# Re-drawing the static order in which four engines alternate between two batches of a decoder kernel

**Profiler page.** One profiled execution on the slowest core, in us unless ns is written; L12 is line 12 of the kernel. 1 busy time (PEld: TensorE's weight loads), 2 busy tenths in 40 slices (PEclk: granted clock), 3 DMA queues, 4 the chain that ended last, 5 costly groups with the idle time before them and its releaser, 6 DMA issues.

```text
span 480.0 us, 5912 instructions
## 1 busy us (share of the span) xinstructions
PE 399.5 (83%) x2048; PEld 311.5 (65%) x2048; DVE 346.2 (72%) x590; ACT 251.5 (52%) x510; POOL 182.6 (38%) x211
## 2 busy tenths in 40 slices
PE   3558997955968789999999998588797789999994
PEld 3436886743746576787777776366585656886683
DVE  2499969898999986472478468998599896654530
ACT  4322437344354347477852688502766535765647
POOL 4601446125353843253150342434734414730103
PEclk9969999877789789999999999795899899999998
DMA  5994100010000000000100001000000000000002
GB/s 144 253 261 126 45 0 1 2 44 1 1 0 0 1 0 1 1 2 0 43 2 1 0 2 44 0 2 1 1 0 0 0 3 1 0 1 0 1 0 89
DMA packets 17372, 12.90 MB, mean 27 GB/s; under 512 B 6759, under 2 KB 16320, under 8 KB 17344
## 3 DMA queue, kind: packets, MB, share of 16 engines
q1 hardware_dynamic: 16880, 12.32, 8.4%
q10 hardware_dynamic: 144, 0.20, 0.8%
q0 software_dynamic: 320, 0.02, 0.0%
HBM read 10.23 MB, written 2.10 MB: 26 GB/s over the span
## 4 chain that ended last, share of the span: by engine, by line
PE 46%; DVE 34%; ACT 9%; issue 4%; DMA 2%; POOL 2%; SPq 1%; POOLq 0%; ACTq 0%; DVEq 0%
PE bank L640 7%; PE bank L605 7%; PE bank L621 6%; PE bank L767 4%; PE bank L749 4%; PE bank L587 4%; DVE arena L1429 3%; PE bank L671 3%; DVE arena L1432 3%; DVE pad L1397 3%; DVE colmax L1406 3%; DVE arena L1458 3%; DVE arena L1353 3%; PE bank L738 2%; DVE pad L1401 2%
## 5 line engine op out<-in xcount | busy, mean ns | idle before, releaser
L1023 POOL TENSOR_TENSOR rstd<-vareps,halfneg 128x2 f32<-128x2 f32 x48 | 33.7, 703 | 159.5 <-ACT xn L847 78.4
L1471 DVE TENSOR_REDUCE smax<-bank 128x8 f32<-128x512 f32 x32 | 22.0, 687 | 37.0 <-PE bank L749 36.7
L621 PE MATMUL bank<-W_out_sb,arena 128*128 128x256 f32 x128 | 35.3, 432 | 6.9 <-ACT arena L960 6.9
L621 PEld LDWEIGHTS bank<-W_out_sb,arena 128*128 128x128 f32 x128 | 26.9, 217 | 13.2 <-ACT arena L960 6.9
L749 PE MATMUL bank<-kbd,arena 128*128 128x512 f32 x64 | 34.4, 619 | 0.1
L1458 DVE SCALAR_TENSOR_TENSOR arena<-pad,acs,arena 128x512 f32<-128x512 f32 x32 | 30.4, 953 | 5.6 <-POOL arena L1106 5.3
L587 PE MATMUL bank<-eye_sb,xn 128*128 128x128 f32 x128 | 22.0, 302 | 12.9 <-POOL xn L1031 9.7
L767 PEld LDWEIGHTS bank<-vbd,arena 128*128 128x128 f32 x256 | 31.3, 192 | 1.6 <-DVE arena L1485 1.2
L767 PE MATMUL bank<-vbd,arena 128*128 128x34 f32 x256 | 31.6, 270 | 0.5 <-DVE arena L1485 0.3
L1406 DVE TENSOR_REDUCE colmax<-arena 128x512 f32<-128x2048 f32 x8 | 30.1, 3766 | 2.4 <-ACT arena L937 2.2
L932 ACT ACTIVATE pad<-bank,fc,fcs 128x512 f32<-128x512 f32 x32 | 24.6, 771 | 12.5 <-PE bank L697 12.3
(11 more groups left out here) (206 smaller groups left out, 1082.6 us busy)
## 6 DMA issues: line engine op xcount, KB each, us to landing
xin<-in_x_dram SPq DMA_DIRECT2D x4, 512.0 KB, 3.8
arena<-in_L_ffn_w_dram SPq DMA_DIRECT2D x2, 1024.0 KB, 7.4
out_dram<-arena SPq DMA_DIRECT2D x8, 256.0 KB, 2.2
pad<-in_L_attn_W_in_dram SPq DMA_DIRECT2D x2, 512.0 KB, 8.1
arena<-in_L_attn_w_in_dram SPq DMA_DIRECT2D x2, 256.0 KB, 4.5
arena<-in_L_xattn_W_dram SPq DMA_DIRECT2D x1, 512.0 KB, 3.9
W_out_sb<-in_L_attn_W_out_dram SPq DMA_DIRECT2D x1, 512.0 KB, 5.7
arena<-in_dft_dram SPq DMA_DIRECT2D x2, 256.0 KB, 5.4
```

The costliest lines, as they stand in the source:

```text
L621: last = pe.matmul(p[tt // 2][:, tt % 2 * D:(tt % 2 + 1) * D], lhs[:, k, tt * P:(tt + 1) * P], weights[:, k, :], start=row is None and k = ...
L1023: done(pool.tensor_tensor(rstd[s][:, 2 * h:2 * h + 2], vareps[s][:, 2 * h:2 * h + 2], halfneg[:, 0:2], ALU.pow), "rstd", s)
```

**Old kernel.**

| quantity | before |
|---|---|
| median of three runs (lowest to highest) | 482.64 us (481.3 to 486.24) |
| the profiled execution, its own time / its span | 481.83 us / 480.0 us |
| mean granted clock of TensorE in it | 0.926 |
| busy: TensorE matmul / weight load | 399.5 us (83%) / 311.5 us (65%) |
| busy: VectorE / ScalarE / GpSimd | 346.2 us (72%) / 251.5 us (52%) / 182.6 us (38%) |

**Computes.**

```python
x = ln(x + L0_attn(x))    # long convolution over time with a learned filter, gates, output projection
x = ln(x + L0_xattn(x, ctx))   # W1 x plus a row of the context's mean
x = ln(x + L0_ffn(x))     # ternary weights, quantised activations, depthwise conv of 3 taps, silu
x = ln(x + L1_attn(x))    # gated projection, depthwise conv of 4 taps, silu, projection
x = ln(x + L1_xattn(x, ctx))   # 16-head softmax attention over 64 context positions
x = ln(x + L1_ffn(x))     # a product with a sparse spectrum, folded into one 256 x 256 matrix
```

**Change tried.**

```diff
@@ -100,25 +100,25 @@
 
 MERGE = {
     "pe":
-        "100100101010100100101111111111010001100101101110011000011111111100111001001010001101100000000011"
-        "010010111101100000001000100011100000011000001111001001100011111010001111001001011011110110000011"
-        "110100101111101000100110101111010111101011000001000111001111110100001100001000110000101110111100"
-        "00000010100001011111101001110010000101111101111111101111111001111011111110111110",
+        "100010101001100010101111111111100001100101101110100000111111111100111000000001111101010000000011"
+        "011000111101100000100001000011000001011000001100101011100101110010101111010000111011111010000011"
+        "111000011111101000110001101111010111101011000001000111101011011100001100100000110001100011110011"
+        "00000001000100111111111001001100010011110101111111101111111001111011111110011111",
     "act":
-        "010001010000011011110100000001100011011110010010000110001001101111101111111111011000001110110100"
-        "010000000000000000100110011100101100010011001110110111001110010110101001000011001010001100111100"
-        "011001001011001100110000110001110111010010110101101111111100011000111111011100100100010110101000"
-        "00100000000010010011111110001110111111001011111010111111101110110001101111101111110001111",
+        "000101010000101011110000000101100110011011010010001100000110101111101111111111010001001111010100"
+        "010000000000000010000111001100100001001110010111101111010111001001010110000011000011001100111100"
+        "001011001010101100110000101001111101100111100010101111111101010000111111011100001011001001101000"
+        "01000000000000100111111001011111111011001110111011101111111100110011001111111111010010111",
     "dve":
-        "000100001100001110010101111100110000010111110010000001110000111101010011011101001111101010100000"
-        "111010110101000100110100101000000110111111101101010100101010010011101101111111111001000000000100"
-        "000110101101111110110011111100101001110000011110000100000001011100001000100000000001100001111000"
-        "101110010111000101000111101001000000000011111111111111110101010010100101100101010111111111110101"
-        "001100110111001000000110111111111100101011111111011100000100110110101001111111100110111000000101"
-        "1111001000001000101011111101101101111110110111010000011100110100",
+        "000100001100001110001011111011010001001011010000011001110000111101010011011011001111111000100000"
+        "111010101010100000001010101100110010111111111001010100101010100011110101111111111000010000000001"
+        "001000110111110111110011111100101001110000011101000100000001011100001000100000000001100001111010"
+        "100110010110100010101110110000010000000111111011111111110100100011110001010101010111111111110000"
+        "110101101010100110000011111111111100110011111110111100000000000000000000000000000000000000000000"
+        "0000001111111111111111111111111111111111111111111111111111111111",
     "pool":
-        "000000110000100000010111011111111110111010000010000000010001110000111111111111111111000000000000"
-        "0000000000111100111111110001011101001011111001000000000000111111111111111111111100001111000111",
+        "000000110000000000111111110111101111011010000000100000010001110000111111111111111111000000000000"
+        "0000000000101111011111110000111101010111100001000100000000111111111111111111111100001111000111",
 }
 
 
```

**Predicted.** VectorE or TensorE was taken to bound each stage; of 44 us of their idle time, 37 us outside the last stretch, a tenth would be recovered: 482.6 - 3.7 = 479 us, 8 in 10 between 470 and 488.

**After the run.** Run time went up by 0.95%.

| | before | after |
|---|---|---|
| median (lowest to highest) of 18 runs each | 482.37 us (480.56 to 486.24) | 486.88 us (485.07 to 490.56) |
| ratio after / before, 95% interval | | 1.0095 [1.0077, 1.0112] |
| the profiled execution, its own time / its span | 481.83 us / 480.0 us | 487.3 us / 485.3 us |
| mean granted clock in it | 0.926 | 0.927 |

A forecast was written before the change was run, and what follows sets the result against it.

The forecast's parts named there:

- The step that failed: Mainly 60 to 120 and 300 to 420 us: a tenth of 37 us idle time of the bounding engine recovered, 3.7 us.
- within 1% of the time before: Whole kernel: time nearly unchanged, chance 0.41, against 0.37 for faster and 0.22 for slower by over 1%.
- the middle: Whole kernel: the predicted time of 479 us, 3.7 us below the 482.6 us taken for the kernel before.
- The way to the other side: In-order queues: steps ahead of their input hold ready work, two holds of 2 to 3 us per round, about 492 us.
- no work changes: All engines: the same instructions are issued, only the order in which the two slots alternate in each queue differs.
- the run of zeros and ones at the end of the VectorE table: VectorE table's end: no effect, as slot 1's last 11 steps run alone and remaining characters call a finished program.
- The bounds of the stages: VectorE busier at 60 to 180 and 300 to 360 us, TensorE at 180 to 300 and the end, level 360 to 420.

**Why the new order is slower, and where the prediction failed.**

**The main cause.** The kernel went from 482.37 to 486.88 us, ratio 1.0095 [1.0077, 1.0112]. The whole loss sits in 33 of the 139 groups of swaps, 16 at 175 to 220 us and 17 at 336 to 376 us: with these 33 in the old order and all others new the kernel took 482.63 us, ratio 0.9998 [0.9979, 1.0016]. The heaviest of them are five groups (one of TensorE, one of VectorE, one of ScalarE, two of GpSimd) where batches 2 and 3 hand over at 338 to 344 us: with those five new and the other 28 old the kernel took 486.08 us, ratio 1.0072, so they cost 0.7%, give or take 0.3%, about 3.6 us. The five with the other 28 left new were not tried, so this price holds with the 28 old. The new order there puts batch 2's work behind batch 3's on three in-order queues at once. On GpSimd the reciprocal deviation of batch 2's layer norm runs behind batch 3's, which first waits 0.72 us for ScalarE. On VectorE an instruction of 0.14 us that needs it (L1278, the shift of the layer norm) runs 3.1 us after its input is there (345.28 against 342.18 us), behind batch 3's quantisation; in the kernel before it ran at once. And TensorE, with batch 3's transposes at the head of its queue, is idle for 3.94 us in one piece, where it idled 0.56 and 2.26 us with work in between. That the five groups cost the time is shown by putting them back; which of the four engines' swaps counts most is not.

**The step that failed** is the guess that a tenth of the 37 us of idle time of the bounding engine is recovered, 3.7 us, mainly at 60 to 120 and 300 to 420 us, because an order drawn for late matmuls should help where the granted clock is 0.83 to 0.97. Nothing in the rows told the sign. Over the six stretches from 60 to 420 us that idle time grew from 36.7 to 41.4 us: instead of 3.7 us less it was 4.7 us more, about the 4.5 us by which the kernel is slower. From 300 to 420 us alone it grew from 18.6 to 22.9 us. From 60 to 120 us it fell from 9.0 to 7.6 us, but from 120 to 180 us it rose from 2.6 to 4.5 us. The new order was 1.4 us ahead at 154 to 171 us; but with the new order up to 175 us alone the kernel took 482.87 us, 0.9998 [0.9976, 1.0020]. In the trace of the full change the lead goes at the next stage, where the 16 matmuls of the query projection take 4.85 instead of 3.67 us at half clock; in that of the new order up to 175 us alone they take 3.62 us, so this part differs by execution. The time lies inside the range of 470 to 488 us, and within 1% of the time before, which was held likeliest (0.41); what failed is the sign of the middle and its reason.

**The way to the other side was told rightly and sized wrongly.** It was that a step set ahead of its input holds the other slot's ready work, two holds of 2 to 3 us in each round, 492 us. Holds are what the trace shows, but most of their length replaces waits that were there already: TensorE's idle time at the hand-over rises from 0.56 + 2.26 + 0.18 = 3.00 to 3.94 us, and the kernel, which was 2.1 us late when it came to the hand-over, is 2.9 us late behind it. Two smaller costs go with it. With 344 to 376 us alone in the new order the kernel took 484.59 us, 1.0039 [1.0012, 1.0066]: VectorE waits 0.59 and 0.57 us for steps of batch 2's convolution on GpSimd. Ahead of the second wait lies a hold on ScalarE, where a step of batch 3 waits 2.73 us for VectorE with a scaled copy of batch 2 behind it (0.72 us of work), whose input from VectorE is there 4.5 us before it runs. With 175 to 220 us alone in the new order it took 483.79 us, 1.0031 [1.0010, 1.0052]: there TensorE bounds in the kernel before, and with batch 1's steps set behind batch 0's attention the chain that ended last leaves it for VectorE and GpSimd from 204.5 to 216.5 us. That this makes the 0.31% is argued, not shown: in that execution the 0.7 us lost there are made up by 350 us.

**Parts don't add.** The hand-over added only 0.09% to the old order (1.0048 with 336 to 376 us new, 1.0039 with 344 to 376 us) and 0.7% to the new one, each give or take 0.3%; the difference of 0.65% is clear of its own interval, 0.5%, but not by much. Taking back 28 costly groups but not the hand-over returned 0.23% of the 0.95%, give or take 0.3%; taking back all 33 returned all. So the part that weighed most in the new order was hardly seen when parts were tried alone.

**What stays open** is how the 0.9 us at the hand-over become some 3.6 us at the end. In the two executions profiled with only the 28 other groups old and with the five of the hand-over old as well, spans 485.5 and 481.6 us, the same steps stand 1.1 us apart before the hand-over, where the order is the same, 1.7 us at 377 us, 2.2 us at 391 us and 3.9 us from 437 us on. The last 1.7 us are a query projection whose 16 matmuls took 4.83 us at half clock with the hand-over new and 3.62 us with it old, and what stands about it; from 379 to 391 us the granted clock was 0.72 and 1.00. This makes the clock a candidate: idle TensorE at the hand-over, and matmuls at half clock on the bounding engine behind it. The mean clock of the executions fits that in this pair (0.919 to 0.930 in ten, 0.932 to 0.939 in twelve; between the middles, 0.926 and 0.935, lie about 0.009 x 2 x 483 us = 9 us more at half clock), but not in the full change: with all groups new, three executions at 0.939 took 486.05 to 486.77 us, and with the 33 groups old four at 0.939 took 481.62 to 484.75 us; and in the trace of the full change the query projection at that place (436 to 440 us) took 3.62 us too. So the mean clock alone does not carry the loss. No run held the clock fixed with the order changed, and the carrier is not shown.

**What held.** That no work changes: the same 2048 matmuls, 398.6 against 399.5 us of busy TensorE. That the run of zeros and ones at the end of the VectorE table is without effect: with it new the kernel that has only the 33 groups old runs at 0.9998. The bounds of the stages hold for the kernel before; with the swaps of 175 to 220 us new, though, the chain leaves TensorE for a time in a stage that TensorE bounded, so a bound read before a re-ordering need not hold after it. The swaps at 220 to 275 us, in another stage bounded by TensorE, alone gave 0.9990 [0.9977, 1.0003].

**What to carry to other kernels.**

In statically interleaved in-order queues, look for short instructions whose result the other engines wait for (here a shift of 0.14 us and a scaled copy of 0.72 us), and keep them ahead of any chain of the other slot that is not ready; a swap of two tokens is cheap to write, and five of them cost about 3.6 us here. The busy shares and the amount of idle time did not tell the sign of this change; idle time was as easily lengthened as filled, so without a look at which input each moved step waits for, the forecast is "about the same" with both sides open. When a step waits, follow the chain back to what released it: GpSimd's moved mask products looked like the cause of two VectorE waits, and the chain went through ScalarE. To find a loss among many small swaps, also put back old parts in the new kernel: here the parts tried alone nearly missed the one that cost the most.

**What the runs showed of the hardware.**

**An equal mean clock hides where the half clock falls.** Both traces have about 71 us at a granted clock of 0.5 (twice the span times one minus the mean), and the mean clock is equal (0.926 and 0.927). About the query projection of batch 0 they differ: in the kernel before the granted clock is 0.69 from 171 to 175 us and 1.00 from 175 to 178 us, in the one after 1.00 and then 0.51, and there the projection's 16 matmuls take 4.85 instead of 3.67 us. TensorE had been idle for 2.04 us shortly before. In another run, with 175 to 275 us new, 1.95 us of idle TensorE came before a stretch of busy matmuls at 0.60 of the clock, and that execution was at 488.76 us, 3.7 us above the median of its kernel (485.09 us); over the eight executions of that kernel the time rises as the mean clock falls, from 482.33 to 483.87 us at 0.926 or 0.927 to 488.67 and 488.76 us at 0.917. Such an idle piece does not decide the clock, however: five kernels with the same order up to 175 us were idle for 2.03 or 2.04 us there in their profiled executions, and the projection took 4.85, 4.93 and 4.72 us in three of them and 3.62 us in two. The kernel of the one with 4.72 us is level with the kernel before (0.9998), so half clock at this place does not by itself make a kernel slower. The Trainium skill ("TensorE: Matmul & The Clock Gate", section "What's actually happening") says that "the default state is throttled, and activity releases the throttle" and that the cold start differs from run to run. The five projections agree that the same order meets the lower clock in one execution and not in another; that busy TensorE releases it agrees with the kernel after, where 3.00 of 3.00 us were busy at 0.51 and the stretch from 180 to 240 us ran at 1.00.

**The order decides how many table loads ScalarE needs.** The kernel before has 11 loads of an activation table, the one after 9, as has the one with 175 to 220 us alone new. The group of the loads ahead of the exponential (count, busy us, mean ns of one, idle before), before and with 175 to 220 us new:

```profile
L976 ACT ACT_TABLE_LOAD x5 | 6.4, 1283 | 0.1
```

```profile
L976 ACT ACT_TABLE_LOAD x4 | 5.1, 1283 | 0.1
```

The other load that goes is one ahead of a silu (L960). Two loads of 1283 ns fewer are 2.6 us of ScalarE, and that kernel is still slower by 0.31%: only 0.64 us of ScalarE lie in the chain that ended last from 190 to 220 us. The Trainium skill ("ScalarE: Activation LUTs", section "What ACT_TABLE_LOAD costs") has the same 1283 ns for one load. It adds about 1380 ns of drain for every switch, and there the traces differ: in the kernel before every load behind an activation starts within 0.02 us of that one's end, and behind seven of the eleven loads the next activation starts within 0.02 us.

**GpSimd beside VectorE.** In the kernel with 344 to 376 us new, a convolution step of VectorE (L1458) took 0.73 us with GpSimd idle (at 372.01 us) and 1.51 us when it began 0.08 us after a mask product of GpSimd of 1.04 us (at 362.19 us). The slow step ended 0.55 us after the mask product, and so did one in the kernel before (360.40 to 361.85 us, beside a GpSimd addition that ended at 361.30 us). The Trainium skill ("SBUF — State Buffer", section "SBUF: two separate sides") says that these two engines share a pair of ports which the one that starts first holds for its whole instruction; these rows agree. One row does not fit as simply: the step at 368.30 us took 0.75 us although a GpSimd instruction (L1101) is recorded from 368.25 us, and it was that one which took longer, 1.27 instead of 0.77 us.
